# One code for both choices of a token, and a table that tells them apart by place

### What does this kernel compute?

```
pos1 = cumsum(mask1, axis=0) - mask1
mask1 = mask1 * (pos1 < capacity)
pos2 = cumsum(mask2, axis=0) - mask2 + sum(mask1, axis=0)
mask2 = mask2 * (pos2 < capacity)
...
expert_in  = einsum('nec,nh->ech', dispatch, x)
hmid       = silu(einsum('ech,ehf->ecf', expert_in, w1) + b1)
expert_out = einsum('ecf,efh->ech', hmid, w2) + b2
y          = einsum('nec,ech->nh', combine, expert_out)
out        = y + 0.1 * shared
```

### What does the change do?

Second choices are sent with the code of the first choices, so the code column is written once. VectorE makes a table `codeQ` with, for each row of the experts' table, FAR for places below the count of the expert's first choices (`cnt1`, at most 1280) and FAR + T for the others. The index of a row's result is now that table's entry minus the code. GpSimd makes one more iota at the start, the row's place within its expert.

```diff
+        posI = sb("posI", [P, E1, CAP // P])
+        codeQ = sb("codeQ", [P, NQ, U])
...
             pool.wait_ge(poolk, 18)
+            gp.iota(posI[:, :, :], pattern=[[0, E1], [P, CAP // P]], base=0, channel_multiplier=1,
+                    allow_small_or_imprecise_dtypes=True).then_inc(poolk, 1)
...
-                    if (k, t) in ((0, NT - 8), (1, HT - 8)):
-                        h = k
-                        pool.wait_ge(sc1[0][h], 16 * HT)
-                        half = slice(h * HT, (h + 1) * HT)
-                        gp.tensor_scalar(disp[:, half, H:H + 1], codes[:, half].unsqueeze(2), float(-T), None,
-                                         ALU.add).then_inc(codes1, 1)
-                        pool.wait_ge(codes1, h + 1)
...
             split_features(2)
+            dve.wait_ge(poolk, 19)
+            link(v.tensor_tensor(codeQ[:, :, :].rearrange("p (e g) u -> p e (g u)", e=E1), posI[:, :, :],
+                                 bc(cnt1[:, :].unsqueeze(2), [P, E1, CAP // P]), ALU.is_ge))
+            link(v.tensor_scalar(codeQ[:, :, :], codeQ[:, :, :], float(T), float(FAR), ALU.mult, ALU.add))
...
-            def q_index(k, turn):
-
+            def q_index(q, k, turn):
+                far = codeQ[:, q, :] if isinstance(q, int) else codeQ[:, ds(q, 1), :].squeeze(1)
                 dve.wait_ge(gx_ld[k], turn * 16 + 16)
-                v.tensor_scalar(grp_i[k][:, :], grp_x[k][:, :, H], -1.0, float(FAR), ALU.mult,
-                                ALU.add).then_inc(q_ix, 1)
+                v.scalar_tensor_tensor(out=grp_i[k][:, :], in0=grp_x[k][:, :, H], scalar=-1.0, in1=far,
+                                       op0=ALU.mult, op1=ALU.add).then_inc(q_ix, 1)
```

More of the change, by code:

```diff
@@ L329, in adaln_moe_two_layers @@
         codes0 = sem("codes0")
-        codes1 = sem("codes1")
         sc1 = [[sem(f"sc1_{k}{h}") for h in range(2)] for k in range(2)]
@@ L1190, in q_stage @@
                 if not (isinstance(q, int) and q + 2 >= NQ):
-                    q_index((b + 2) % NX, it2 + (b + 2) // NX)
+                    q_index(q + 2, (b + 2) % NX, it2 + (b + 2) // NX)
                     q_low(q + 2, b % 2)
@@ L1199, in _ @@
             split_weights(0, 16, 0)
-            q_index(0, 0)
+            q_index(0, 0, 0)
             q_low(0, 0)
             add1(NG - 1)
-            q_index(1, 0)
+            q_index(1, 1, 0)
             q_low(1, 1)
```

### What did one profiled run look like?

One profiled execution on the slowest core, in us unless ns is written; L12 is line 12 of the kernel. 1 busy time (PEld: TensorE's weight loads), 2 busy tenths in 40 slices (PEclk: granted clock), 3 DMA queues, 4 the chain that ended last, 5 costly groups with the idle time before them and its releaser, 6 DMA issues.

```text
span 572.5 us, 10077 instructions
## 1 busy us (share of the span) xinstructions
PE 464.8 (81%) x3132; PEld 394.2 (69%) x3133; DVE 253.4 (44%) x799; ACT 250.3 (44%) x580; POOL 234.5 (41%) x255
## 2 busy tenths in 40 slices
PE   6896598978888989999766854499999999999900
PEld 4785564566667756787655643288999999999900
DVE  1144267845555554446557911053323333333136
ACT  2353453235555543556215231034555555555424
POOL 2023535215555455003273777500255555555520
PEclk8897989999999999999877787589999999999965
DMA  9999921102222107000010111200242434412059
GB/s 247 370 339 368 356 62 37 39 23 75 68 68 66 43 11 210 21 2 21 18 51 26 42 52 50 61 23 1 66 110 67 123 109 112 118 49 75 29 169 283
DMA packets 66129, 58.12 MB, mean 102 GB/s; under 512 B 9484, under 2 KB 53151, under 8 KB 66098
## 3 DMA queue, kind: packets, MB, share of 16 engines
q1 hardware_dynamic: 58402, 44.12, 26.4%
q0 software_dynamic: 7168, 12.56, 6.6%
q10 hardware_dynamic: 528, 1.05, 0.6%
HBM read 30.35 MB, written 29.59 MB: 105 GB/s over the span
## 4 chain that ended last, share of the span: by engine, by line
PE 67%; DVE 9%; issue 8%; another core or an unknown queue 7%; DMA 4%; ACT 2%; POOL 1%; SPq 1%; POOLq 0%; DVEq 0%; ACTq 0%
PE PS L1570 12%; PE PS L1229 8%; PE PS L1286 7%; PE PS L1528 5%; PE PS L1366 3%; PE PS L1560 3%; PE PS L1558 3%; PE PS L1559 3%; PE PS L1490 3%; PE PS L1318 2%; PE PS L1327 2%; PE PS L1351 2%; PE PS L1442 2%; PE PS L1444 1%
## 5 line engine op out<-in xcount | busy, mean ns | idle before, releaser
L602 POOL DMA_INDIRECT back<-grp_y,grp_i x80 | 79.5, 994 | 100.4 <-DVE grp_y L1186 79.7
L584 POOL DMA_INDIRECT rows<-disp,slot x64 | 63.6, 993 | 75.2 <-DVE slot L1032 55.5
L1570 PE MATMUL PS<-w2r,act 128*128 128x128 f32 x640 | 78.1, 275 | 1.0 <-ACT act L758 1.0
L1570 PEld LDWEIGHTS PS<-w2r,act 128*128 128x128 f32 x640 | 74.8, 192 | 1.5 <-DVE grp_y L1186 1.4
L758 ACT ACTIVATE act<-PS,b1r 128x256 f32<-128x256 f32 x160 | 63.7, 476 | 19.9 <-PE PS L1560 16.9
L561 POOL DMA_INDIRECT back<-act,blk_i x48 | 46.9, 976 | 60.9 <-DVE act L975 41.7
L550 POOL DMA_INDIRECT rows<-disp,slot x32 | 32.6, 1018 | 67.5 <-issue 54.8
L1186 DVE TENSOR_TENSOR grp_y<-PS,b2r 128x256 f32<-128x256 f32 x40 | 17.0, 425 | 93.1 <-PE PS L1570 81.0
L1528 PE MATMUL PS<-sw,act 128*128 128x128 f32 x256 | 37.4, 309 | 15.4 <-issue 14.0
L1558 PE MATMUL PS<-xh,w1h 128*128 128x256 f32 x160 | 48.3, 302 | 0.0
L1528 PEld LDWEIGHTS PS<-sw,act 128*128 128x128 f32 x256 | 35.8, 223 | 17.8 <-issue 16.8
(11 more groups left out here) (241 smaller groups left out, 965.2 us busy)
## 6 DMA issues: line engine op xcount, KB each, us to landing
rows<-zrow SPq DMA_DIRECT2D x32, 260.0 KB, 5.0
grp_x<-rows SPq DMA_DIRECT2D x40, 130.0 KB
w_raw<-in_f_gate_up SPq DMA_DIRECT2D x8, 512.0 KB, 9.5
back<-zrow SPq DMA_DIRECT2D x8, 512.0 KB
back<-back SPq DMA_DIRECT2D x16, 256.0 KB, 5.0
blk_x<-rows SPq DMA_DIRECT2D x48, 65.0 KB
acc<-in_x SPq DMA_DIRECT2D x8, 256.0 KB, 5.6
y0g<-back SPq DMA_DIRECT2D x8, 256.0 KB, 3.2
```

What stands on the lines that cost most here:

```text
L584: gp.indirect_dma_start(rows1, bass.IndirectOffsetOnAxis(ap=slot[:, k, t:t + 1], axis=0), disp[:, t, :], None, bounds_check=E1 * CAP - 1, ...
L602: gp.indirect_dma_start(back1, bass.IndirectOffsetOnAxis(ap=grp_i[v % NX][:, u:u + 1], axis=0), grp_y[k][:, u, :], None, bounds_check=last ...
L1570: last = mm(PS[5 + k][:, u * P:(u + 1) * P], act[k][:, c, u * P:(u + 1) * P], w2r[e][:, c, :], start=c == 0, stop=c == C1 - 1)
```

### What were the times without the change?

| | |
|---|---|
| time, median of 3 runs | 573.08 us (572.37 to 577.65) |
| time of the profiled execution | 574.71 us |
| its span in the trace | 572.5 us |
| TensorE busy | 464.8 us (81%) |
| VectorE busy | 253.4 us (44%) |
| ScalarE busy | 250.3 us (44%) |
| GpSimd busy | 234.5 us (41%) |
| scatters of the second layer (L584) | 64, 63.6 us busy, first 265.3 us, last starts 367.22 us |
| second choices' slots written by VectorE (L1137) | 325.32 us, for 0.21 us |
| last first-choice scatter | 324.42 us, for 1.10 us |

### What did the forecast say?

The prediction took the stall to end with the last scatter, with all behind it moving 0.8 us sooner and VectorE's additions hidden. Sum: 573.1 - 0.8 = 572.3 us; it predicted 572.2 us, range 568.5 to 575.5.

### Faster or slower?

The kernel now needs 1.2% more time.

| | before | after |
|---|---|---|
| median of 34 runs | 575.79 us (564.24 to 583.70) | 577.95 us (572.05 to 584.17) |
| mean of the same runs | 575.34 us | 577.96 us |
| profiled execution | 574.71 us | 573.52 us |
| its span | 572.5 us | 571.5 us |
| VectorE busy | 253.4 us | 252.8 us |

The kernel got slower: the measured ratio is 1.0122 (95% interval 1.0081 to 1.0164). That ratio leaves out runs more than 1.5% above each kernel's own fastest, and one run of before at 564.24 us pulls that limit down, so the plain medians, 2.2 us or 0.4% apart, and the means, 2.6 us apart (95% interval 1.0 to 4.3 us), are the better size.

The account below looks back on a forecast made before the run.

Parts of the forecast that it names:

- The step on the first pause: GpSimd, before the second choices: removing the 0.9 us pause gains nothing, as VectorE delivers slots only at 325.5 us.
- The step on the second pause: GpSimd, among the second choices' scatters: removing the 0.77 us pause starts the last scatter about 0.8 us sooner.
- The step on the stall: ScalarE, 335 to 372.0 us: crawl ends with the scatters, so TensorE's shared work and all behind moves 0.8 us sooner.
- The rival: ScalarE, 335 to 372 us: pauseless scatters stretch five steps by some 4 us, to 577 us; over 1% slower: 0.05.
- The steps on VectorE: VectorE: two table operations about 0.2 us each, index operations 0.1 to 0.3 us longer per 3.43 us stage, all hidden.
- The base: Time of the whole kernel before the change, 573.1 us, from which the predicted gain of 0.8 us was subtracted.

Follow-up runs that it names:

- quick trace: The changed kernel's first profiled execution, with no further edit: 573.52 us, span 571.5 us; its second trace has a span of 580.2 us.

### Why was the prediction wrong?

**The main cause.** The change takes two short pauses, of 0.8 to 0.9 us each, out of GpSimd's stream of scatters, and TensorE, which then computes the shared expert and the second layer's adapters, works more slowly the less that stream is broken. With eight such pauses added to the changed kernel it took 557.08 us (among the second choices) or 565.40 us (among the first), against 577.95 us; with the second choices' scatters left out, 545.98 us. With the two old pauses put back and all of VectorE's new work kept, the kernel took 576.29 us beside 575.88 us of the kernel before and 578.90 us of the changed one. That pauses relieve TensorE is shown by the first set of runs. That the two old ones account for all of the 2.6 us that the change costs in the mean is less firm: the runs with them put back are 2.5 us below the changed kernel in the mean, with a 95% interval of 0.0 to 5.0 us.

**Where it shows.** The old pause among the first choices stood at 315 us in the kernel before. Some 7 us later VectorE needs a count from TensorE before it can write the second choices' slots. With the old pause it waited 0.45 us for it (kernel before) and 2.21 us (pauses put back); in the five traces without it (the changed kernel twice, and three kernels that differ from it only behind this point) 3.40, 3.40, 4.18, 4.21 and 4.24 us; with eight pauses among the first choices 0.45 us. The means of the first two sets, 1.3 and 3.9 us, differ by 2.6 us, about what was lost, and the sets do not overlap. With only two traces on one side this places the loss better than it sizes it. The rest of the kernel shows no loss. From the slots to the expert loop it took 73.3 and 74.0 us with the old pauses, 73.2 and 72.6 us in the two traces of the changed kernel. The loop took 173.9 us in the kernel before and 174.0 us in the mean of the seven traces with VectorE's new work (172.9 to 175.3). The clock times of the slots say less: they carry the start of the first scatter, which came anywhere from 262.9 to 267.7 us.

**The step on the first pause: the one that failed.** The prediction called this pause of 0.9 us absorbed, since GpSimd finished the first choices only when the slots for the second came. It priced the pause as GpSimd's time alone. What it left out was TensorE's pace, on which the time of the slots depends: without the pause VectorE waited 3.4 to 4.2 us for the count, with it 0.45 and 2.21 us. With eight pauses among the first choices it took 48.3 us from the first scatter to the slots, against 61.2 us in the changed kernel's quick trace.

**The step on the second pause: it held.** It said that the last scatter would start 0.8 us sooner, and that all behind it would follow. The stream did shorten, from 40.89 to 40.03 us, and the stretch from slots to loop by 0.1 to 1.4 us in the traces. This fits the predicted gain, at most about half of the loss ahead of it. One pause there brought no relief that shows: in the kernel before, with the pauses put back, and in both traces of the changed kernel alike, ScalarE got just four products of the shared expert between its last table load and the end of the stream. Eight pauses there took 20 us off the same stretch. Why one shows nothing is open.

**The step on the stall: misread in part.** The prediction noticed that ScalarE crawled from 335 us until just after the last scatter, and took the two as linked. That link holds: without the second choices' scatters ScalarE takes a group of four products every 6.4 us. But it said that the matmul results lay ready. They did not: TensorE's records run up to 29 us ahead of its results, and TensorE itself was slow. It also assumed that only the end of the stream counts. The gaps in the stream count more: the stream with eight short pauses among the second choices is 6.6 us longer and its kernel 21 us faster.

**The rival, close in number by luck.** The prediction named a stream without pauses as the strongest way to a slower kernel, with 577 us as its time; 577.95 us came. The idea was right, but the number added 4 us, for ScalarE's crawling steps, to a base that was 2.7 us too low; 2.6 us were lost, and the traces show them ahead of those steps. Why the stall should depend on what each engine fetches, as the prediction put it, no run shows. With a range ending at 575.5 us and a chance of 0.05 for a kernel over 1% slower, this way was priced too low: the measured ratio is 1.0122, though the plain medians lie 0.4% apart.

**The steps on VectorE.** That its new work is hidden was right. The table took 0.23 and 0.20 us, as forecast. The index operation was to take 0.1 to 0.3 us longer; it took 151 ns in place of 159, so that term was too large.

**The base.** The prediction started from 573.08 us, the median of three runs; 34 runs gave 575.79 us. That alone took 2.7 us from the margin of the range, in a kernel whose single executions lie 10 us apart.

**What stays open.** By what the scatters slow TensorE isn't shown: no run tells the generation of descriptors on GpSimd from their traffic. Traffic by its amount alone doesn't fit: in the expert loop the DMA engines move 98 GB/s and TensorE is busy for 108.91 of 110 us, in the crawl they move 55 GB/s and it is busy for 24.65 of 50 us. The Trainium skill, SBUF — State Buffer, section SBUF: two separate sides, says of the engines' memory ports that "PE, ACT, and DVE's dedicated pair never wait on anyone". Here TensorE gets 104 matmuls through in 50 us while scatters are streamed, against 264 with short breaks between them, so something does hold it up; whether it is a memory port, no run shows. Why the expert loop, with two scatters every 3.4 us and idle time between the pairs, shows no crawl fits the pauses, but was not tried by itself. The two old pauses were not put back one at a time.

### What carries over to other kernels?

A pause on an engine that streams work to the DMA queues isn't free to remove: look at the pace of the others while it streams, above all for matmuls that start late with "issue" as their only reason. If a crawl ends when the stream does, try breaks in the stream before shortening it; here eight breaks of 0.8 us among 32 scatters were worth 21 us. And where single executions lie 10 us apart, take the base and the trace from several of them before a change of 1 us is priced.

### What did the runs show of the hardware?

- With 32 indirect scatters sent 1.29 us apart, TensorE took up to 7.7 us for three matmuls of 512 columns, which come every 0.7 us once the scatters are over (the gap between ScalarE's fourth and third product, 365.75 - 358.06 us). With a break of about 1.07 us in place of 0.30 us after every fourth one it nearly kept its normal pace, four such products every 6.1 to 7.3 us.
- A break needs no landing: breaks of about 2.4 us in which all scatters landed gave 564.84 us, breaks of 1.07 us without that gave 557.08 us. The first shows no crawl, the second almost none.
- The crawl is no matter of DMA bytes alone: it came at 55 GB/s, while TensorE was full at 98 GB/s in the expert loop.
- During the crawl the granted clock falls too: 0.62 of full speed in the mean of 325 to 375 us, between its levels of 1.2 and 2.4 GHz, against 0.90 with the breaks. It follows the crawl rather than makes it, since half the clock would at most double the 0.12 us of a matmul (3.73 us for 32), and they come over 2 us apart.
- TensorE's records can stand up to 29 us ahead of its results, so in a stall the consumer's timeline has to be read, not TensorE's own.
